# Global attention: where projections, row scores and norms of a pair of heads stand among its twelve chunks

### What is the reference?

```python
qkv = (X @ W_qkv + b_qkv).reshape(b, l, H, 3, D)
Q, K, V = qkv[..., 0, :], qkv[..., 1, :], qkv[..., 2, :]
scores = einsum('bqhd,bkhd->bhqk', Q, K) / D ** 0.5 + alibi     # causal
weights = softmax(scores, axis=-1)
attn = einsum('bhqk,bkhd->bqhd', weights, V)
return attn.reshape(b, l, H * D) @ W_out + b_out
# x = x + 0.5 * ffn(layernorm(x)); x = x + attn(layernorm(x)); x = x + 0.5 * ffn(layernorm(x))
```

### What was edited?

`AT` gives for each chunk the row scores of the next pair. These were in chunks 2 to 11, two each in chunks 3 and 4; now they are in chunks 3 to 11, two each in 7 and 9, and the last one (`LATE`) in chunk 0 of the pair itself. The four projections, which were in chunks 0 to 3, are in 0, 2, 4 and 6. The transposes of the second half's maxima move from chunk 0 to 2 and those of the first half from 7 to 9; outputs from chunks 4 and 5 to 3 and 5; the sums of the first half from 6 to 7; the second block of values from 9 to 10; the norms from 1 and 6 to 2 and 8. ScalarE signals the copied maxima once per head instead of once for both. PSUM banks and the semaphores waited for follow from that.

```diff
@@ -176,7 +176,8 @@
         NADD = ADDED[-1]
         ROWS = [(n, k) for n in range(NB) for k in range(0, (n + 1) * P, HALF)]
         NR = len(ROWS)
-        AT = {2: ROWS[0:1], 3: ROWS[1:3], 4: ROWS[3:5]} | {c: [ROWS[c]] for c in range(5, NCH)}
+        AT = {c: ROWS[c - 3:c - 2] for c in range(3, 7)} | {7: ROWS[4:6], 8: ROWS[6:7], 9: ROWS[7:9], 10: ROWS[9:10], 11: ROWS[10:11]}
+        LATE = ROWS[-1]
 
         def hi(j):
             return rows(j)
@@ -602,7 +603,7 @@
                     qn = (b + 1) * HALF - q0
                     if kb == 0:
                         pe.wait_ge(aqm_done, it * 4 + 2 * b + 2)
-                        pe.wait_ge(arow_done, it * 2 + b + 1)
+                        pe.wait_ge(arow_done, it * 4 + 2 * b + j + 1)
                     if not first:
                         pe.wait_ge(ap_done[j], it * NCH + c)
                     to = psum[:, 4 + j, 0:qn]
@@ -632,53 +633,52 @@
                                   aprobs[:, c % 3, j, 0:qn], start=(kb == 0), stop=end, skip_group_check=True)
                     last.then_inc(apv_done, 1)
 
-                def summed(it, b, free):
+                def summed(it, b, bank, free):
 
                     pe.wait_ge(*free)
                     for j in range(2):
                         pe.wait_ge(acc_done[j], it * NADD + (ADDED[3] if b == 0 else NADD))
                     for j in range(2):
-                        last = mm(psum[rows(j), b, :], ones[:, 0:D], acc[:, b, j, :], start=True, stop=True,
+                        last = mm(psum[rows(j), bank, :], ones[:, 0:D], acc[:, b, j, :], start=True, stop=True,
                                   skip_group_check=True)
                     last.then_inc(asum_done[b], 1)
 
-                def output(it, b, free, bank=0):
+                def output(it, b, bank, free):
 
                     pe.wait_ge(*free)
                     if b == 0:
                         pe.wait_ge(awo_in, it * 16 + 16)
                     pe.wait_ge(aon_done[b], it + 1)
-                    mm(psum[:, bank + b, :], awo[:, :], ot[:, half(b)], start=True, stop=True).then_inc(awo_done, 1)
+                    mm(psum[:, bank, :], awo[:, :], ot[:, half(b)], start=True, stop=True).then_inc(awo_done, 1)
 
                 def pair(it, q, first=False, last=False):
 
                     def service(c):
                         g = it + 1
-                        if c == 0:
-                            turn_maxima(it, 1, 0, (avcopy_done, it * 2 + 1))
+                        if c == 0 and not last:
+                            project(g, 1 - q, 0, 0, 1, (arow_done, it * 4 + 2))
+                        if c == 1 and not first:
+                            summed(it - 1, 1, 0, (avcopy_done, it * 2 + 2))
+                        if c == 2:
+                            turn_maxima(it, 1, 1, (arow_done, it * 4 + 2) if last else (alo_done, g * 4 + 1))
                             if not last:
-                                project(g, 1 - q, 0, 0, 1, (avcopy_done, it * 2 + 2))
-                        if c == 1:
-                            if not last:
-                                project(g, 1 - q, 1, 0, 0, (arow_done, it * 2 + 2))
-                            if not first:
-                                summed(it - 1, 1, (avcopy_done, it * 2 + 2) if last else (alo_done, g * 4 + 1))
-                        if c == 2 and not last:
+                                project(g, 1 - q, 1, 0, 0, (alo_done, g * 4 - 1) if first else (arc_done, it * 2))
+                        if c == 3 and not first:
+                            output(it - 1, 0, 1, (arow_done, it * 4 + 4))
+                        if c == 4 and not last:
                             project(g, 1 - q, 0, 1, 0, (alo_done, g * 4 + 2))
-                        if c == 3 and not last:
-                            project(g, 1 - q, 1, 1, 1, (alo_done, g * 4 + 1) if first else (arc_done, it * 2))
-                        if c == 4 and not first:
-                            output(it - 1, 0, (arow_done, it * 2 + 2) if last else (alo_done, g * 4 + 3))
                         if c == 5 and not first:
-                            output(it - 1, 1, (arc_done, it * 2) if last else (alo_done, g * 4 + 4))
-                        if c == 6:
-                            summed(it, 0, (alo_done, g * 4 + 3) if first else (att_done, it * 2 - 1))
-                        if c == 7 and not last:
-                            turn_maxima(g, 0, 1, (alo_done, g * 4 + 4) if first else (att_done, it * 2))
+                            output(it - 1, 1, 1, (att_done, it * 2 - 1))
+                        if c == 6 and not last:
+                            project(g, 1 - q, 1, 1, 0, (alo_done, g * 4 + 3))
+                        if c == 7:
+                            summed(it, 0, 1, (arow_done, it * 4 + 4) if first else (att_done, it * 2))
                         if c == 8 and not last:
-                            values(g, 0, 0, (arc_done, it * 2 + 1))
+                            values(g, 0, 0, (alo_done, g * 4 + 4))
                         if c == 9 and not last:
-                            values(g, 1, 1, (arow_done, g * 2 + 1))
+                            turn_maxima(g, 0, 1, (arc_done, it * 2 + 1))
+                        if c == 10 and not last:
+                            values(g, 1, 0, (avcopy_done, g * 2 + 1))
 
                     for c in range(NCH):
                         for j in range(2):
@@ -693,6 +693,8 @@
                         weighted(it, q, c)
                         if steps:
                             row_scores(it + 1, 1 - q, steps[-1])
+                        if c == 0 and not first:
+                            row_scores(it, q, LATE)
 
                 it = s * APAIRS
                 pe.wait_ge(ln_done, (s * LNS + 1 + LAYERS) * 2 + 2)
@@ -712,9 +714,9 @@
                         pair(s * APAIRS + p * 2 + (1 + i), 1 - i)
                 it = s * APAIRS + (APAIRS - 1)
                 pair(it, 1, last=True)
-                summed(it, 1, (att_done, it * 2))
-                output(it, 0, (amax_done, it * NR + NR), 2)
-                output(it, 1, (amax_done, it * NR + NR), 2)
+                summed(it, 1, 0, (arc_done, it * 2))
+                output(it, 0, 2, (amax_done, it * NR + NR))
+                output(it, 1, 3, (amax_done, it * NR + NR))
 
             for l in range(LAYERS):
                 prepared(l)
@@ -892,13 +894,12 @@
                 def maxima(g, q, b, bank):
                     act.wait_ge(arowt_done, g * 2 + b + 1)
                     for j in range(2):
-                        last = fn(aqm[q][j][D:AUG, half(b)], psum[D:AUG, bank, :], ACT.Copy)
-                    last.then_inc(arow_done, 1)
-
-                def inverse_sums(it, b):
+                        fn(aqm[q][j][D:AUG, half(b)], psum[D:AUG, bank, :], ACT.Copy).then_inc(arow_done, 1)
+
+                def inverse_sums(it, b, bank):
                     act.wait_ge(asum_done[b], it + 1)
                     act.wait_ge(aon_done[b], it)
-                    fn(rsum[:, b, :], psum[:, b, :], ACT.Ln).then_inc(arc_done, 1)
+                    fn(rsum[:, b, :], psum[:, bank, :], ACT.Ln).then_inc(arc_done, 1)
                     act.wait_ge(arc_done, it * 2 + b + 1)
                     fn(rsum[:, b, :], rsum[:, b, :], ACT.Exp, scale=-1.0).then_inc(ars_done, 1)
 
@@ -922,17 +923,16 @@
                                 weights(it, q, c + 1, j, cols, first)
                             elif not last:
                                 weights(it + 1, 1 - q, 0, j, cols)
-                        if c == 0:
-                            maxima(it, q, 1, 0)
-                        if not last:
-                            if c < 4:
-                                keys(it + 1, 1 - q, (0, 1, 0, 1)[c], c // 2, (1, 0, 0, 1)[c])
-                            if c == 7:
-                                maxima(it + 1, 1 - q, 0, 1)
                         if c == 1 and not first:
-                            inverse_sums(it - 1, 1)
-                        if c == 6:
-                            inverse_sums(it, 0)
+                            inverse_sums(it - 1, 1, 0)
+                        if c == 2:
+                            maxima(it, q, 1, 1)
+                        if c in (0, 2, 4, 6) and not last:
+                            keys(it + 1, 1 - q, c // 2 % 2, c // 4, 1 if c == 0 else 0)
+                        if c == 7:
+                            inverse_sums(it, 0, 1)
+                        if c == 9 and not last:
+                            maxima(it + 1, 1 - q, 0, 1)
 
                 it = s * APAIRS
                 for b in range(2):
@@ -948,7 +948,7 @@
                         pair(s * APAIRS + p * 2 + (1 + i), 1 - i, (half_pairs + p) * 16 + (32 if i == 0 else 32))
                 it = s * APAIRS + (APAIRS - 1)
                 pair(it, 1, None, last=True)
-                inverse_sums(it, 1)
+                inverse_sums(it, 1, 0)
 
```

(24 more changed lines are left out.)

### Where does the old version spend its time?

One profiled execution on the slowest core, in us unless ns is written; L12 is line 12 of the kernel. 1 busy time (PEld: TensorE's weight loads), 2 busy tenths in 40 slices (PEclk: granted clock), 3 DMA queues, 4 the chain that ended last, 5 costly groups with the idle time before them and its releaser, 6 DMA issues.

```text
span 3390.9 us, 58685 instructions
## 1 busy us (share of the span) xinstructions
PE 2897.2 (85%) x19136; PEld 1701.2 (50%) x19136; DVE 2047.5 (60%) x4307; ACT 2006.5 (59%) x5037; POOL 1226.8 (36%) x1228
## 2 busy tenths in 40 slices
PE   6887888889888799888988879998898877988888
PEld 4553444466555344445655534444565543444555
DVE  7655555467665555546766555555667655555566
ACT  5664555567666455556766645556676654555666
POOL 3322444433332244443343124445324312444422
PEclk8997999899899799989999989998998998999899
DMA  2000111000000011100000010010001001110000
GB/s 101 1 1 18 34 33 31 1 2 1 30 1 1 19 33 33 31 2 1 1 30 1 1 33 28 24 31 2 1 2 30 1 2 33 32 33 17 2 1 7
DMA packets 41277, 58.28 MB, mean 17 GB/s; under 512 B 9168, under 2 KB 30288, under 8 KB 40784
## 3 DMA queue, kind: packets, MB, share of 16 engines
q1 hardware_dynamic: 41040, 55.21, 5.3%
HBM read 53.09 MB, written 2.10 MB: 16 GB/s over the span
## 4 chain that ended last, share of the span: by engine, by line
PE 57%; ACT 18%; DVE 14%; issue 8%; POOL 1%; SPq 0%; ACTq 0%; DVEq 0%; DMA 0%; POOLq 0%
PE psum L631 5%; ACT psum L814 5%; PE psum L582 4%; PE psum L610 4%; DVE lsq L1207 4%; PE psum L440 4%; ACT akk L887 4%; PE psum L407 3%; PE psum L612 3%; PE psum L481 3%; PE psum L422 3%; PE psum L491 3%; PE psum L380 2%; PE psum L354 2%; PE psum L482 2%
## 5 line engine op out<-in xcount | busy, mean ns | idle before, releaser
L915 ACT ACTIVATE aprobs<-psum,acol 128x512 f32<-128x512 f32 (+3 forms) x768 | 407.8, 577 | 534.2 <-PE psum L612 267.1
L309 POOL TENSOR_TENSOR acc<-acc,aprobs 128x512 f32<-128x512 f32 (+3 forms) x512 | 449.7, 901 | 373.7 <-ACT aprobs L915 373.7
L1207 DVE CUSTOM_DVE_ANT_0 lsq<-psum,arow 128x512 f32<-128x512 f32 (+3 forms) x768 | 396.8, 554 | 292.2 <-PE psum L586 201.5
L269 POOL TENSOR_TENSOR rot<-rot,tsin 128x512 f32<-128x512 f32 x256 | 328.0, 1281 | 640.8 <-DVE tsin L1024 640.8
L814 ACT ACTIVATE psum<-psum,negm 128x128 f32<-128x128 f32 x1024 | 355.8, 361 | 79.9 <-DVE negm L1035 78.6
L278 POOL TENSOR_TENSOR rot<-rot,rn 128x512 f32<-128x512 f32 x256 | 268.0, 1068 | 246.2 <-ACT rn L799 245.7
L631 PE MATMUL psum<-aprobs,v 128*64 128x512 f32 (+3 forms) x1536 | 336.5, 517 | 0.0
L610 PE MATMUL psum<-aqq,akk 128*128 128x512 f32 (+3 forms) x768 | 332.1, 433 | 5.0 <-ACT aqm L895 5.0
L582 PE MATMUL psum<-akk,aqq 64*128 64x512 f32 (+3 forms) x768 | 186.0, 481 | 150.8 <-DVE mz L1207 106.9
L440 PE MATMUL psum<-pt,vw 64*128 64x128 f32 x2048 | 281.9, 283 | 22.0 <-ACT pt L819 22.0
L612 PE MATMUL psum<-aqm,akl 96*128 96x512 f32 (+3 forms) x768 | 280.2, 365 | 0.0
(11 more groups left out here) (132 smaller groups left out, 6316.4 us busy)
## 6 DMA issues: line engine op xcount, KB each, us to landing
arow<-a_rows SPq DMA_DIRECT2D x64, 512.0 KB, 4.8
awq<-a_proj SPq DMA_DIRECT2D x64, 64.5 KB, 1.8
xn<-xt SPq DMA_DIRECT2D x5, 512.0 KB, 3.3
tab<-tables SPq DMA_DIRECT2D x2, 1024.0 KB, 8.8
awv<-a_val SPq DMA_DIRECT2D x32, 64.0 KB, 3.8
abv<-a_bv SPq DMA_DIRECT2D x32, 64.0 KB, 3.8
awo<-a_out SPq DMA_DIRECT2D x32, 64.0 KB, 1.8
out<-x SPq DMA_DIRECT2D x4, 512.0 KB, 2.7
```

The source lines that it names most:

```text
L269: nc.gpsimd.tensor_tensor(r, r, tsin[:, i, :], ALU.add).then_inc((addq_done, addk_done)[i], 1)
L309: nc.gpsimd.tensor_tensor(to, to, new, ALU.add).then_inc(acc_done[j], 1)
L915: fn(aprobs[:, c % 3, j, 0:qn], psum[:, 4 + j, 0:qn], ACT.Exp, bias=acol[:, q, j, kb:kb + 1], scale=D ** -0.5).then_inc(ap_done[j], 1)
L1207: last = nc.vector.tensor_tensor_reduce(junk[:, j, 0:kn], psum[:, 2 + j, 0:kn], arow[:, j, k:k + kn], 1.0, -3e38, ALU.add, ALU.max, accum_ ...
```

### How long did it take before?

| what | before |
|---|---|
| time, median of 3 runs | 3400.16 us |
| the profiled execution, its time | 3392.76 us |
| its span | 3390.9 us |
| TensorE busy | 2897.2 us (85%) |
| VectorE busy | 2047.5 us (60%) |
| ScalarE busy | 2006.5 us (59%) |
| GpSimd busy | 1226.8 us (36%) |
| mean granted TensorE clock | 0.931 of full speed |
| row scores, L582: busy, idle before them | 186.0 us, 150.8 us |
| transposes of the maxima, L595: idle before them | 54.1 us |

### What did the forecast say?

TensorE was taken to set the pace, unevenly fed. Holes of 4.3 us plus 1.5 us slow clock, less 1.4 us new waits, net 4.4 us in each of 28 pairs: 123 us, so 3277 us, range 3235 to 3350.

### Did it help?

Change in run time: -4.7%.

The kernel after took 3244.72 us in the median of 4 runs (3242.11 to 3250.22), the kernel before 3402.55 us beside it: a ratio of 0.9534, 95% interval 0.951 to 0.9558, or 157.8 us less. The profiled execution took 3247.24 us, its span is 3245.4 us. First the page after, the span line and the busy times by engine.

What follows compares the result with a forecast made beforehand.

Steps and rivals of the forecast that it cites:

- TensorE bounds the stage, and its holes are the gain: Attention pairs: TensorE sets the pace but idles waiting for VectorE; no work is removed, holes of about 4.3 us a pair.
- 0.89 us ahead of the transposes: TensorE's wait before the transposes of the maxima, which should go when they move two chunks later.
- New waits of about 1.4 us: Expected at the fourth row score, one chunk behind the last projection, and at the doubled steps of chunks 7 and 9.
- The slow clock, 1.5 us a pair: Behind the 2.13 us hole the granted clock was 0.62 over 4 us, costing about 1.5 us.
- The way to the other side: Chunk 7 hole over 2 us with slow clock, chunk 4 scores waiting; 1 us a pair worse, 3428 us; slower chance 0.06.
- the spreading of the projections over chunks 0, 2, 4 and 6: Gives VectorE a whole chunk, about 3 us of matmuls, per projection's parts and one row maximum, about 3.7 us at most.

### Why was the prediction right, and by how much it fell short?

The main cause of the gain: in the kernel before, VectorE, which works its program in order, had an operation ahead of a row maximum that was long or waited for another engine, while TensorE needed that maximum for its next row score; the change moves such operations out of the way. With nothing changed in the kernel before but one row maximum taken ahead of a projection's parts on VectorE, a hole of 2.13 us became one of 0.82 us and the kernel took 3355.63 us, 41 us less. In the kernel after, TensorE's idle time ahead of the row scores is 94.0 us, where it was 150.8 us. A second, smaller cause: the last row score crosses into the next pair and the transposes of its maxima stand two chunks later, and the wait of 0.9 us ahead of the transposes, 25.2 us in all, is gone. Over the attention stage of the four sequences TensorE's idle time fell by 92.9 us (205.9 to 113.0 us) and, mostly since the clock stays up behind the shorter holes, its busy time by 63.4 us (1308.4 to 1245.0 us). Together that is 156.3 us; the timed medians, 3402.55 and 3244.72 us, differ by 157.8.

**TensorE bounds the stage, and its holes are the gain: right.** The forecast counted about 4.3 us of holes in each pair, the longest 2.13 us behind a projection's parts, and 0.89 us ahead of the transposes. Afterwards the holes of a pair add to 1.11 us and none stands before the transposes. By TensorE's busy time a steady pair was idle 4.58 us before and 1.12 after. Over the stage its idle time fell by 92.9 us, 3.3 us for each of the 28 pairs, against the forecast's 4.3 - 1.4 = 2.9.

**New waits of about 1.4 us: right at two of three places, slightly high.** They were forecast at the fourth row score and at the doubled chunks 7 and 9. The trace has 0.57, 0.28 and 0.26 us: at the second row score of chunk 7 and at both of chunk 9. There is none at the fourth row score.

**The slow clock, 1.5 us a pair: this is the term that was too small.** It was taken from one window of 4 us at 0.62 in one pair of sequence 0. A second pair bears out the price of that one stretch (44.21 us with it, 42.59 without). But 24 of the 28 pairs had a slow stretch, and in nine of them it was about twice as long or longer. In sequence 1 the granted clock was 0.50 from 1200.3 to 1207.1 us, and the first pair of sequence 0 had about 10 us of it. Windows of 4 us behind that pair's hole in the kernel before:

```profile
316.00:320.00 4.00, 3.87 (x13) 0.98 (x11) 2.20 (x8) 1.28 (x2) 2.51 (x2) 0.53 0.12 32
320.00:324.00 4.00, 4.00 (x10) 1.64 (x10) 1.31 (x4) 1.37 (x2) 1.19 (x1) 0.50 0.00 0
324.00:328.00 4.00, 4.00 (x16) 2.07 (x16) 0.51 (x4) 1.32 (x3) 2.04 (x3) 0.69 0.02 4
```

The busy time that went is 63.4 us or 2.3 us a pair, not 1.5. Up to about 0.5 us of this may be something other than the clock, since in two pairs that ran at 1.00 throughout TensorE was busy 38.01 us before and 37.49 after; where that lies was not traced. The 0.8 us more of busy time, with 0.4 us more of idle time, is the way from the forecast 3277 us to the measured 3244.7, which lies inside the range of 3235 to 3350. The Trainium skill's page "TensorE: Matmul & The Clock Gate" (section "Terms") puts the penalty of a throttled stretch at its time times one less the granted share; by that rule the whole span gives 3390.9 x (1 - 0.931) - 3245.4 x (1 - 0.945) = 55 us, an estimate. TensorE's busy time over the whole span fell by 58.1 us, so the trace agrees.

**The way to the other side (a hole over 2 us in chunk 7 that brings the clock down, and a wait for the maxima in chunk 4): it did not happen, but the first half of it was real.** With VectorE's norms put one chunk earlier, the row score of chunk 7 waited 1.87 instead of 0.57 us and the kernel took 3324.05 us, 79 us more than after the change. With one row maximum of chunk 7 taken twice the wait was 2.07 us and the kernel took 3348.64 us, 104 us more. The order chosen stands 1.3 us away from losing half the gain.

**What of the change does it: the means were not right as forecast.** The forecast gave the spreading of the projections over chunks 0, 2, 4 and 6 as the means, since it leaves VectorE a whole chunk for each projection's parts. The runs divide it otherwise. With the projections left in chunks 0 to 3 and only the row scores later, the holes there went, but VectorE's norm took their place with 1.87 us, and only 30 us were gained (3366.62 us). With that norm two chunks later as well, 3313.84 us: a little over half of the gain, from a table and one number. The last row score and the transposes behind it, put back alone, cost 46 to 55 us (3290.65 us), of which the transposes' wait is 0.99 of 1.9 us a pair.

Spreading the projections was not tried alone, but the last two of these kernels put a size on it. Both have the last row score and the transposes in their old places; one has the projections in chunks 0 to 3 and an attention stage of 1427.4 us, the other has them spread, with its row scores and outputs arranged to go with that, and 1409.4 us. The 18.0 us between them are all busy time (1264.2 against 1245.8 us) and no idle time (163.2 against 163.6 us). The matmuls of the projections wait 6.8 us less (19.7 against 26.5 us), those of the row scores 7.2 us more (117.3 against 110.1 us). So once the rows and the norm stand later, spreading takes away no idle time on balance, though that is what it was forecast to do. Whether it would have closed the holes of the kernel before by itself stays open. Most of the 18 us is not the clock: in a steady pair of each, both at a granted clock of 1.00, TensorE is busy 38.29 against 37.56 us (37.49 in the kernel after). Which matmul records shrink was not traced further.

The Trainium skill's page "Perfetto Trace Analysis" (section "Tensor Engine Instruction (MATMUL, LD_WEIGHTS)") says that the ends of matmuls are estimated by the profiler and that VectorE's and ScalarE's queues are strictly first in, first out. The second agrees with this case's trace: in the kernel with only the row scores later a row maximum started at 411.67 us, right behind the norm that had waited 1.81 us, though its scores had been ready for more than a microsecond. The first no run here shows.

### What carries over to other kernels?

Where several engines' fixed programs feed each other, look at what stands *ahead* of the operation that the bottleneck waits for, in its own engine's order: a short operation that waits for a third engine holds up everything behind it, and moving it by one chunk was worth 79 us here. Prefer several waits below 1 us to one of 2 us on TensorE, and keep them apart: two of 0.61 and 0.82 us, 1.8 us from each other, were followed by a slow stretch here, though nothing shows that the distance alone did it. When a hole is priced, add the slow matmuls behind it, and read them over many rounds of a loop: behind the same hole of 2.1 us the slow stretch was anything from nothing to about 7 us here. After moving one operation out of the way, read the timeline again for the next one that steps into its place.

### What did the runs show of the hardware?

One longer hole in each pair cost clock, and several short ones well apart did not. Holes of 0.58, 0.59, 0.79 and 0.99 us in each pair left the granted clock at 1.00 over 290 us of pairs; no two of them are closer than 3.8 us (busy time up by 0.8 us over the stage). Shown here for the kernel with the last row score and transposes put back:

```profile
304.80:595.00 290.20, 269.14 (x1408) 133.28 (x1404) 177.34 (x466) 177.99 (x314) 140.89 (x161) 1.00 0.10 29
```

One hole of 1.87 or 2.03 us in each pair, in the kernel with the norms earlier, brought it to 0.96 over the same 290 us, and to 0.92 in the pair that lost most:

```profile
408.32:448.90 40.58, 40.03 (x196) 20.14 (x196) 24.05 (x62) 24.92 (x44) 18.45 (x22) 0.92 0.11 34
```

The length of the longest hole does not decide it. In the kernel before with one row maximum taken ahead of a projection's parts, and nothing else changed, no hole near it was over 0.9 us; but two of 0.61 and 0.82 us stood 1.8 us apart in one pair, and right behind them the clock was 0.51 over 3.5 us:

```profile
405.00:408.50 3.50, 3.50 (x8) 1.33 (x8) 2.94 (x7) 1.78 (x3) 2.27 (x2) 0.51 0.14 36
```

The next pair of that kernel had holes of 0.62 and 0.69 us at the same places and kept its clock. Whether it is the distance between holes that decides was not tested by itself. The total idle time does not decide it either: the kernel with the norms earlier has 150.1 us of idle in the stage and is busy 1293.9 us, the one with the last row score and transposes put back 163.6 us of idle and is busy 1245.8 us. Nor is it certain behind a hole: in the kernel before, four of the 28 pairs, with a hole of 2.12 us like the others, had no slow stretch. The levels seen were 0.50 and 1.00, which are 1.2 and 2.4 GHz; windows between them mix the two.
